# Cross-attention softmax: the exponential of each head read from PSUM with the negated row maximum as its bias

### What does this kernel compute?

```python
q = (x @ Wq).reshape(b, n, HEADS, DIM_HEAD).transpose(0, 2, 1, 3)
k = (context @ Wk).reshape(b, m, HEADS, DIM_HEAD).transpose(0, 2, 1, 3)
v = (context @ Wv).reshape(b, m, HEADS, DIM_HEAD).transpose(0, 2, 1, 3)
scores = jnp.einsum('bhnd,bhmd->bhnm', q, k) * scale
attn = jax.nn.softmax(scores, axis=-1)
out = jnp.einsum('bhnm,bhmd->bhnd', attn, v)
...
return out @ Wo + bo
...
x = _layernorm(x + _L0_xattn_ref(x, ctx_1024, ...), axis=-1)
```

### What was edited?

The subtraction on VectorE is gone. VectorE takes the maximum of a bank's four heads with its sign turned (`less`), and ScalarE takes the exponential of each head straight from the bank, with that head's column of `less` as the bias: eight activations of 77 columns a tile in place of one of 616. The exponential becomes two steps in the list, one a bank, placed 0.35 to 0.37 of a unit behind the bank's product, and a bank is given back by the exponential. The waits for the buffer that is written go from VectorE to ScalarE.

```diff
-        smax = sb("smax", [P, 2, CH // 2])
+        less = sb("less", [P, 2, CH])
...
-                    at += [(c, "cross", 2 * n), (c + steps[0], "cross", 2 * n + 1), (c + steps[1], "cross_exp", n),
+                    at += [(c, "cross", 2 * n), (c + steps[0], "cross", 2 * n + 1), (c + 0.35, "cross_exp", 2 * n),
+                           (c + steps[0] + 0.37, "cross_exp", 2 * n + 1),
                            (c + steps[2], "cross_sum", n), (c + steps[3], "pT", 2 * n),
...
                 elif kind == "cross_exp":
-                    act.wait_ge(s2_ready, 2 * n + 2)
-                    nc.scalar.activation(s2_of(n), s2_of(n), ACT.Exp).then_inc(s2_exp, 1)
+                    tile, a = divmod(n, 2)
+                    act.wait_ge(less_ready, n + 1)
+                    if a == 0 and 2 <= tile < LATE:
+                        act.wait_ge(p2T_psum, 2 * (tile - 1))
+                    elif a == 0 and tile == 1:
+                        act.wait_ge(vo_out, 16 * B)
+                    for j in range(CH // 2):
+                        h = a * CH // 2 + j
+                        last = nc.scalar.activation(s2_of(tile)[:, h * M:(h + 1) * M],
+                                                    bank("cross", n)[:, j * M:(j + 1) * M], ACT.Exp,
+                                                    bias=less[:, tile % 2, h:h + 1])
+                    last.then_inc(s2_exp, 1)
...
                 tile, a = divmod(n, 2)
                 dve.wait_ge(s2_psum, n + 1)
-                sc = bank("cross", n)[:, 0:CM // 2].rearrange("p (h m) -> p h m", m=M)
-                if tile >= 1:
-                    dve.wait_ge(s2_ready, n - 1)
-                after(v.tensor_reduce(smax[:, a, :], sc, AX.X, ALU.max))
-                if 2 <= tile < LATE:
-                    dve.wait_ge(p2T_psum, 2 * (tile - 1))
-                elif tile == 1:
-                    dve.wait_ge(vo_out, 16 * B)
-                v.tensor_tensor(s2_of(tile)[:, a * (CM // 2):(a + 1) * (CM // 2)].rearrange("p (h m) -> p h m", m=M),
-                                sc, smax[:, a, :].unsqueeze(2).broadcast_to([P, CH // 2, M]),
-                                ALU.subtract).then_inc(s2_ready, 1)
+                if tile >= 2:
+                    dve.wait_ge(s2_exp, 2 * (tile - 2) + a + 1)
+                v.tensor_reduce(less[:, tile % 2, a * CH // 2:(a + 1) * CH // 2],
+                                bank("cross", n)[:, 0:CM // 2].rearrange("p (h m) -> p h m", m=M), AX.X, ALU.max,
+                                negate=True).then_inc(less_ready, 1)
...
-                    dve.wait_ge(s2_exp, n + 1)
+                    dve.wait_ge(s2_exp, 2 * n + 2)
...
-                       "cross": lambda n: (s2_ready, n + 1), "pT": lambda n: (p2T_ready, n + 1),
+                       "cross": lambda n: (s2_exp, n + 1), "pT": lambda n: (p2T_ready, n + 1),
```

More of the change, by code:

```diff
@@ L202, in decoder_kernel @@
         vo_out, vo_in = sem("vo_out"), [sem(f"vo_in{b}") for b in range(B)]
-        s2_psum, s2_ready, s2_exp = sem("s2_psum"), sem("s2_ready"), sem("s2_exp")
+        s2_psum, less_ready, s2_exp = sem("s2_psum"), sem("less_ready"), sem("s2_exp")
         srec_ready, p2_ready = sem("srec_ready"), sem("p2_ready")
```

### What does the profiler show before the change?

One profiled execution on the slowest core, in us unless ns is written; L12 is line 12 of the kernel. 1 busy time (PEld: TensorE's weight loads), 2 busy tenths in 40 slices (PEclk: granted clock), 3 DMA queues, 4 the chain that ended last, 5 costly groups with the idle time before them and its releaser, 6 DMA issues.

```text
span 311.9 us, 4641 instructions
## 1 busy us (share of the span) xinstructions
PE 208.4 (67%) x1528; PEld 117.1 (38%) x1529; DVE 191.1 (61%) x566; ACT 167.8 (54%) x268; POOL 106.3 (34%) x172
## 2 busy tenths in 40 slices
PE   0677975767839889967788787987727551741410
PEld 0345762123414445432344533455424541411310
DVE  0488679301498995749875255654345846596972
ACT  1174668277855655657476766874101410984343
POOL 6030246131660334166145344344310413341231
PEclk9999999599996979987999989999776995695555
DMA  4700143993005800000490000000000000000022
GB/s 126 214 0 3 40 119 86 130 193 102 1 2 102 167 3 2 0 2 2 79 190 3 3 0 2 0 2 0 0 2 2 0 0 0 0 2 0 1 67 67
DMA packets 37460, 13.38 MB, mean 43 GB/s; under 512 B 25859, under 2 KB 37051, under 8 KB 37435
## 3 DMA queue, kind: packets, MB, share of 16 engines
q1 hardware_dynamic: 36680, 12.51, 18.4%
q10 hardware_dynamic: 755, 0.55, 0.6%
HBM read 4.45 MB, written 2.31 MB: 22 GB/s over the span
## 4 chain that ended last, share of the span: by engine, by line
PE 34%; DVE 27%; issue 10%; ACT 8%; POOL 5%; POOLq 0%; ACTq 0%; DVEq 0%
PE avb L1146 8%; PE banks L1278 6%; PE banks L1091 5%; PE ring L1135 4%; PE banks L1260 3%; DVE X L690 3%; DVE hmaxs L1012 2%; DVE stat L684 2%; PE banks L1224 2%; ACT PT L513 2%; PE ring L1260 1%; DVE qkn L699 1%; DVE QK L1020 1%; DVE ssum L962 1%; POOL rstd L491 1%
## 5 line engine op out<-in xcount | busy, mean ns | idle before, releaser
L513 ACT ACTIVATE PT<-ring 128x1024 f32<-128x1024 f32 x64 | 64.8, 1022 | 37.5 <-PE ring L1135 37.4
L428 POOL TENSOR_SCALAR_AFFINE_SELECT PT<-PT 128x256 f32<-128x256 f32 (+1 forms) x96 | 47.3, 526 | 16.9 <-ACT PT L516 16.9
L1146 PE MATMUL avb<-PT,v_aug 128*32 128x128 f32 (+3 forms) x512 | 45.2, 474 | 2.2 <-POOL PT L428 2.2
L1135 PE MATMUL ring<-QK 51*128 51x384 bf16 (+3 forms) x256 | 36.0, 320 | 4.2 <-ACT PT L513 3.6
L460 POOL TENSOR_TENSOR s<-s,srec 128x616 f32<-128x616 f32 x12 | 14.6, 1217 | 55.1 <-DVE srec L964 55.1
L1135 PEld LDWEIGHTS ring<-QK 51*128 51x128 bf16 x256 | 10.7, 95 | 35.7 <-issue 20.2
L1146 PEld LDWEIGHTS avb<-PT,v_aug 128*32 128x32 f32 x512 | 13.8, 113 | 20.6 <-issue 15.1
L1278 PE MATMUL banks<-VO,late 128*128 128x128 f32 (+1 forms) x120 | 18.7, 310 | 3.6 <-ACT late L598 3.6
L1091 PE MATMUL banks<-ident,X 128*128 128x128 f32 x32 | 6.5, 339 | 21.3 <-DVE X L690 13.9
L1260 PE MATMUL banks<-A,late 128*128 128x308 f32 x52 | 19.1, 479 | 1.1 <-DVE o_nat L816 1.1
L516 ACT ACTIVATE PT<-ring 128x512 f32<-128x512 f32 x32 | 19.1, 597 | 1.0 <-PE ring L1135 1.0
(11 more groups left out here) (186 smaller groups left out, 433.4 us busy)
## 6 DMA issues: line engine op xcount, KB each, us to landing
X<-in_x_dram SPq DMA_DIRECT2D x4, 256.0 KB, 7.6
VO<-vo_d SPq DMA_DIRECT2D x4, 256.0 KB
out_dram<-X SPq DMA_DIRECT2D x4, 256.0 KB, 2.3
vo_d<-late SPq DMA_DIRECT2D x2, 308.0 KB
vo_d<-s SPq DMA_DIRECT2D x2, 308.0 KB
QK<-NS SPq DMA_TRANSPOSE x24, 3.4
wk_sb<-in_L_xattn_Wk_dram SPq DMA_DIRECT2D x1, 256.0 KB, 8.1
wv_sb<-in_L_xattn_Wv_dram SPq DMA_DIRECT2D x1, 256.0 KB, 8.8
```

The costliest lines, as they stand in the source:

```text
L428: last = pool.affine_select(out=v, in_=v, pattern=[[0, v.shape[1]], [1, P]], compare_op=ALU.is_ge, fill=0.0, base=0, channel_multiplier=-1)
L513: nc.scalar.activation(PT[:, s % NPT, 1024 * r:1024 * r + w], ring[:, n % 2, 0:w], ACT.Exp).then_inc(probs_ready, 1)
L1135: last = pe.matmul(ring[:, n % 2, 512 * a + col:512 * a + col + S - kt * P], QK[at, b % 2, 1, j, kt * P:(kt + 1) * P], QK[at, b % 2, 0, j, ...
L1146: last = pe.matmul(avb[32 * j:32 * j + 32, kt * P:S], v_aug[:, b % 2, kt, h * VW:h * VW + 32], PT[:, (2 * u + j // 2) % NPT, col:col + S - ...
```

### What were the times without the change?

| | |
|---|---|
| time, median of three runs | 312.53 us (312.31 to 320.71) |
| the profiled execution: time, span | 313.61 us, 311.9 us |
| TensorE busy | 208.4 us, 67% of the span |
| VectorE busy | 191.1 us, 61% |
| ScalarE busy | 167.8 us, 54% |
| GpSimd busy | 106.3 us, 34% |
| chain that ended last | TensorE 34%, VectorE 27%, issue 10%, ScalarE 8%, GpSimd 5% |

### Did it help?

New time over old: 1.0296, so slower.

The change makes the kernel slower: 323.11 us in the median against 313.06 us for the kernel before beside it, a ratio of 1.0296 with an interval of [1.0251, 1.0341]. The profiled execution has a span of 321.8 us against 311.9.

What follows compares the result with a forecast made beforehand. The prediction took ScalarE, left nearly full beside elements 1 and 2, to hold the kernel up: 3 + 3 + 1 - 1.5 = 5.5 us, less about 0.5 for VectorE's relief elsewhere, gave 317.5 us, range 310.5 to 325.

Steps and rivals of the forecast that it cites:

- the likeliest class, within 2%: Whole kernel: chance 0.52 for within 2%, against 0.42 for slower and 0.06 for faster by over 2%.
- What bounds the kernel there: Beside elements 1 and 2: no engine full before; the change leaves ScalarE nearly full, in order, score exponentials queued behind.
- ScalarE's added time: Cross-attention exponentials on ScalarE: 0.28 us for each short activation, 2.3 us a tile, 1.6 more than before, 25 us in all.
- How much of it shows: Elements 1 and 2: about half of the 6.4 us added to each surfaces, 3 us for each.
- the 5.0 forecast: Whole kernel: 3 + 3 + 1 - 1.5 = 5.5 us, less about 0.5 for VectorE's relief elsewhere.
- Element 0 and VectorE: Beside element 0: 1 us slower, with 15.5 us idle on ScalarE and VectorE relieved; 15.3 us off VectorE over 16 tiles.
- The tail: After the last score steps: starts sooner, without two subtractions before the first exponential, ScalarE mostly idle; 1.5 us off.
- The other side: Whole kernel: ScalarE's idle time swallows all short activations; only VectorE's relief beside element 0 and in the tail shows, 309.5 us.

### Why was the prediction half right?

The main cause of the slowdown is ScalarE's queue time for eight short exponentials a tile in place of one long one, and most of that is the bias operand that each of them carries: 0.74 of the 1.05 us that a tile takes longer there. With the changed order and all its waits kept, one exponential a bank (two of 308 columns a tile, no operand) brought the ratio from 1.030 to 0.987; with eight and no bias operand it was 0.996. In the kernel before, with nothing changed but the exponential cut in eight with a bias operand, the ratio was 1.044. The forecast of a slower kernel held (317.5 us forecast, 323.1 measured, inside the range of 310.5 to 325), but the size was about half of what came, and the likeliest class, within 2%, was the wrong one.

- **What bounds the kernel there.** The forecast took ScalarE to be nearly full in elements 1 and 2 with the change, and so to hold the kernel up. ScalarE does hold it up, but not by being full: in element 1 it is busy for 22.42 of 32.44 us.
- **ScalarE's added time.** Forecast: 0.28 us for each short activation, 1.6 us more a tile, 25 us in all, from four copies of 128 columns with a column operand. Measured: 0.83 us for four, 1.05 us more a tile, about 17 us over 16 tiles. The forecast counted the lengths of records, which overlap, and its row was of instructions that read SBUF; eight of 77 columns with the operand that read SBUF take 1.99 us from start to next start, and these, which read PSUM, 1.66.
- **How much of it shows.** This is the step that failed. The forecast had about half of the added time show in the stages of elements 1 and 2, 3 of 6.4 us each, since ScalarE had 8.5 to 10.6 us idle in 30. Measured: these stages grew by 5.5 and 4.0 us, with ScalarE's busy time up by 4.0 and 4.1. With extra products on TensorE that held its clock full in element 1 of both kernels, element 1 grew by 3.93 us for 3.94 us more of ScalarE, and element 2 by 3.24 for 4.01. Over the whole kernel about four fifths of the added queue time shows: 1.04 us a tile, 16.6 us in all, went with some 13 us between one exponential a bank and the change. The idle time was the wrong measure of room. In element 1 of the changed kernel the short exponentials are 22.1% of the chain that ended last, 7.2 us, where the kernel before has a single exponential of the cross-attention, 0.72 us, on it. What follows them waits: over the whole kernel VectorE's sums waited 12.5 us for the short exponentials, and TensorE 5.1 us, where in the kernel before the sums waited 10.1 us for the long ones and TensorE not at all. ScalarE's idle time there, 8.51 us with the extra products and 8.51 before, was mostly waiting for steps of the same chain: with the extra products 4.3 us for TensorE's scores and 4.0 for VectorE's maximum.
- **What cancelled.** The added time was forecast half too large and the share of it that shows too small, so the forecast came nearer than its steps deserve: with 1.05 us a tile and the same share, elements 1 and 2 would have been given 2 us each. Of the 4.9 us between the 5.0 forecast and the 9.9 of the profiled executions, elements 1 and 2 make 3.5 and the tail 2.2; element 0 and the rest give back 0.8.
- **Element 0 and VectorE.** Forecast: 1 us slower there, with VectorE's relief counted in. Measured 0.6. The two parts behind it are larger: with one exponential a bank, ScalarE's time as before and VectorE relieved, the stage took 28.3 us in place of 31.4, at a clock of 0.92 against 0.87. The change gave some 3 us there and took back 3.5 to 3.7: at a clock of 0.92, in the changed kernel with the extra products, the stage took 31.8. Over the whole kernel VectorE's busy time fell by 12.1 us, where the forecast had added up 15.3.
- **The tail.** Forecast 1.5 us shorter; measured 0.7 longer (76.7 against 76.0 us). The first transposes did come 0.8 us sooner after the copy of x1, but two groups of four exponentials, 0.97 and 0.87 us, then stood between the copies of transposed probabilities. Put later in the order, they left a tail of 75.2 us, 0.8 below the kernel before and half of the forecast gain. The forecast had costed the tail by ScalarE's idle time and not by what stands between which steps.
- **The other side.** The forecast named 309.5 us, without adding it up, as the way to a faster kernel: all the short activations swallowed, and only VectorE's relief left. With one exponential a bank and no subtraction on any engine, the kernel took 309.3 us; that the two figures meet shows nothing of the working, as 1.65 of the 6.2 us gained in the profiled execution lie ahead of the first cross-attention, where the two kernels do the same. A gain of 1.3% was there, and the price of the activations with a bias took it away.
- **TensorE's clock.** Not in the forecast. The granted clock fell from 1.00 to 0.84 and 0.88 in the stages of elements 1 and 2, to the 1.2 GHz level (0.50) from 150 to 156 us and from 202 to 208, behind stretches of 3.66 and 2.10 us in which TensorE stood idle. In the kernel before it stayed at 1.00 behind stretches of 2.97 and 2.10 us; why it fell in the one and not in the other stays open. With TensorE kept at work ahead of them the clock of element 1 was full and its stage 1.6 us shorter, but still 3.93 us longer than before, and the ratio did not improve (1.040); so the clock is not the main cause. What it adds to other executions stays open.

The Trainium skill's page "ScalarE: Activation LUTs", section "What ACT_TABLE_LOAD costs", gives 186 ns plus 0.833 ns an element for an activation with immediate scale and bias, and about 93 ns more for each column operand. For 77 columns that page's figures give an estimate of 250 ns without the operand and 343 ns with it; the traces come close, with 261 and 341 ns out of PSUM, and 261 and 350 ns out of SBUF.

### What carries over to other kernels?

A bias that differs by head forces one activation a head, and each pays its start and its operand again. What a subtraction saves on VectorE is to be set against the growth of ScalarE's queue time, read from start to next start: here 0.96 us a tile off VectorE went with a gain of 1.3%, and 1.04 us a tile more on ScalarE cost 4.2%. An engine's idle time is not room for more work where the added work stands on the chain that ends last: look at what ended that idle time, and at who waits for the step that grows. When steps move in a fixed order, look at which steps they now stand between.

### What did the runs show of the hardware that was not expected?

- Of the short activations, those that read PSUM and write to SBUF follow each other more closely than those that read SBUF and write over what they read: four of 77 columns without an operand take (0.61 - 0.25) / 3 = 0.12 us from start to start, eight of the others (1.36 - 0.26) / 7 = 0.16 us. Which of the two differences makes it was not separated.
- The bias operand adds about 0.09 us to each, whether it is a different column each time (0.83 against 0.46 us for four) or the same column of zeros (1.99 against 1.25 us for eight).
- TensorE at full clock through the stage of element 1 took 1.6 us off that stage of the changed kernel (32.44 to 30.88 us) and left it 3.93 us longer than in the kernel before; over the whole kernel no gain was seen, 1.040 with the extra products against 1.030 without them.
